# A decoder block on one core: queries and keys computed directly in turned layout, rotary partners by a VectorE shuffle

### Which function is being tuned?

```python
x = x + attn(layernorm(x), Wq, Wk, Wv, ...)      # the part the change acts on
x = x + xattn(layernorm(x), ctx, QW, KW, VW)
x = x + moe(layernorm(x), router_w, w1, v1, w2)

def attn(x, Wq, Wk, Wv, ...):                    # D=512, 16 query heads, 4 kv heads, 2 halves of DH=32
    q, k, v = x @ Wq, x @ Wk, x @ Wv             # 1024, 256 and 256 columns
    q1, q2 = rope(q[..., :32]), rope(q[..., 32:])   # o1 = x1*cos - x2*sin, o2 = x1*sin + x2*cos
    k1, k2 = rope(k[..., :32]), rope(k[..., 32:])
    a1 = softmax(q1 @ k1.T / sqrt(32) + causal)
    a2 = softmax(q2 @ k2.T / sqrt(32) + causal)
    out = (a1 - lam * a2) @ v
    out = groupnorm(out)                         # per sequence and head
    return out @ Wo
```

### What was edited?

The weight columns are reordered (values, keys, queries), and the operands of the query and key products are exchanged: the weights are now the stationary side and the turned input the moving side, so that queries and keys come out with features on partitions and tokens along the row. Each of five blocks (`rp0` to `rp3` queries, `rp4` keys) is two groups of four products of 256 columns; values stay as they were, in products of 256 columns. VectorE's stream shuffle brings each rotary partner (16 partitions away) into place, and the transposes and ScalarE's copies of them go. The row factors now vary along the row: they are written to DRAM, read back broadcast to all partitions, and GpSimd multiplies the cosine and sine tables with them once per round. The last query block's product stands at the round's end, after the first scores of the next sequence. In the opening the first weights are loaded first, the centring of the three weight parts uses banks 0 to 3 and is interleaved with the products, and TensorE no longer waits for the constants.

```diff
-            turns[s] ... ["qT3"] * s1, "kT", "qT0", "qT1", "qT2"
+            sums: ["v0", "rp4"], ["rp0", "qx0", "qx1"], ["rp1", "x0", "x1"], ["rp2", "x2"], ["v1", "x3"], ["vx1"], ["h0"], ["rp3", "h1"]
 # SyncE
-        sp.dma_start(xt[:, :, :], rows_of(x, 0)).then_inc(x_in, 16)
+        projection(0)
         sp.dma_start(tab[:, :], tabs).then_inc(consts_in, 16)
         sp.dma_start(col[:, :], cols).then_inc(consts_in, 16)
+        projection(1)
+        sp.dma_start(xT[:, :, :], xturn[0]).then_inc(xT_in, 16)
+        projection(2)
+        sp.dma_start(xt[:, :, :], rows_of(x, 0)).then_inc(x_in, 16)
...
+                sp.wait_ge(rooted[0], TT * (r + 2))
+                sp.dma_start(factors[0, :].rearrange("(t p) -> p t", p=P), rstd[:, 0:TT], allow_slow_non_contiguous=True).then_inc(factors_out, 16)
+                sp.wait_ge(factors_out, 16 * (r + 2))
+                sp.dma_start(rbc[:, :], factors.broadcast_to([P, T])).then_inc(factors_in, 16)
 # GpSimd
-                nc.gpsimd.tensor_tensor(qk[:, k // 3, lo:lo + n], rope1[:, k % 2, 0:n], rope2[:, k % 2, 0:n],
-                                        ALU.add).then_inc(rope_sum, 1)
+                if m < 4:
+                    a, b, to = rope1[:, m % 2, :, :], rope2[:, m % 2, :, :], qT[:, 2 * m:2 * m + 2, :]
+                    nc.gpsimd.tensor_tensor(b, b, sinr[:, :].unsqueeze(1).broadcast_to([P, 2, T]), ALU.mult).then_inc(sine_in, 1)
+                else:
+                    a, b, to = rope_k[:, 0, :, :], rope_k[:, 1, :, :], kT[:, :, :]
+                nc.gpsimd.tensor_tensor(to, a, b, ALU.add).then_inc(rope_sum, 1)
+            def tables():
+                pool.wait_ge(factors_in, 16 * (r + 2))
+                nc.gpsimd.tensor_tensor(cosr[:, :], tab[:, COS:COS + T], rbc[:, :], ALU.mult)
+                nc.gpsimd.tensor_tensor(sinr[:, :], tab[:, SIN:SIN + T], rbc[:, :], ALU.mult).then_inc(tabled, 1)
 # ScalarE
-            if s1:
-                halves(turns, "kT", kT[:, :, :])
-                halves(turns, "qT0", qT[:, 0:2, :])
...
 # VectorE, rope of one block (the three scalar_tensor_tensor of before go)
+                if m == 4:
+                    vec.stream_shuffle(rope_k[:, 1, :, :], src, OTHER)
+                    vec.scalar_tensor_tensor(out=rope_k[:, 0, :, :], in0=src, scalar=-SCALE, op0=ALU.mult, op1=ALU.mult, in1=cos)
+                    vec.scalar_tensor_tensor(out=rope_k[:, 1, :, :], in0=rope_k[:, 1, :, :], scalar=-SCALE, op0=ALU.mult, op1=ALU.mult, in1=sin)
+                else:
+                    vec.stream_shuffle(rope2[:, m % 2, :, :], src, OTHER)
+                    vec.tensor_tensor(rope1[:, m % 2, :, :], src, cos, ALU.mult).then_inc(freed, 1)
 # TensorE
-                product(("qa", "qb", "kv")[part] + str(t),
-                        [[(xT[:, c, t * P:(t + 1) * P], wqkv_sb[:, c, part * BANK:(part + 1) * BANK]) for c in range(KC)]])
+            def value(t):
+                product(f"v{t}", [[(xT[:, c, t * P:(t + 1) * P], wqkv_sb[:, c, 0:KV * HD]) for c in range(KC)]], KV * HD)
+            def rotary(b):
+                at = (KV * HD if b == 4 else BANK + 2 * P * b)
+                product(f"rp{b}", [[(wqkv_sb[:, c, at + u * P:at + (u + 1) * P], xT[:, c, :]) for c in range(KC)]
+                                   for u in range(2)], T)
...
-                pe.wait_ge(rope_sum, (r + 2) * (3 * TT))
-                turn("kT", [qk[:, t, (UNITS + g) * P:(UNITS + g + 1) * P] for g in range(2) for t in range(TT)])
-                turn_queries(0)
...
+                pe.wait_ge(rope_sum, (r + 1) * BLOCKS + 4)
                 scores([(0, 0)])
-                turn_queries(1)
             collect(7)
             if s1:
-                turn_queries(2)
-                turn_queries(3)
+                rotary(3)
             if s2:
                 pe.wait_ge(gstat, r + 1)
-                product("gmean", [[(heads, gmv[:, :, 0])]], UNITS)
+                ps, done = begin(pe, turns, "gmean")
+                mm(ps[:, 0:UNITS], heads, gmv[:, :, 0], True, True).then_inc(done, 1)
```

More of the change, by code:

```diff
@@ L24 @@
 NQKV = NQK + KV * HD
-ROPE_PARTS = [(0, 512), (512, 512), (1024, 256)]
+BLOCKS = 5
+OTHER = [d ^ DH // 2 for d in range(DH)]
 BANK = 512
@@ L162, in at, with build @@
         return self.nc.alloc_sbuf_tensor_at(name, shape, FP32, offset=self.base + offset)
-def build(nc, x, xturn, ctx, wqkv, wo, wx, wr, cols, tabs, wexp, out, table, toks):
+def build(nc, x, xturn, ctx, wqkv, wo, wx, wr, cols, tabs, wexp, out, table, toks, factors):
     with ExitStack() as stack:
@@ L175, in build @@
         with ExitStack() as st:
-            attention(nc, st, psum, place, x, xturn, ctx, wqkv, wo, wx, wr, cols, tabs, wexp, out, table, found, tab, w_slot, w_in)
+            attention(nc, st, psum, place, x, xturn, ctx, wqkv, wo, wx, wr, cols, tabs, wexp, out, table, factors, found, tab, w_slot, w_in)
         with ExitStack() as st:
@@ L192, in alone, with attention @@
     eng.nop(nofuse=True)
-def attention(nc, st, psum, place, x, xturn, ctx, wqkv, wo, wx, wr, cols, tabs, wexp, out, table, found, tab, w_slot, w_in):
+def attention(nc, st, psum, place, x, xturn, ctx, wqkv, wo, wx, wr, cols, tabs, wexp, out, table, factors, found, tab, w_slot, w_in):
     def sb(name, shape, dt=FP32):
@@ L200, in sem @@
         return st.enter_context(nc.semaphore(name))
-    slab = {name: place.at(name, shape, AT[name]) for name, shape in SLAB_PLAN if name not in ("pad", "spare")}
+    slab = {name: place.at(name, shape, AT[name]) for name, shape in SLAB_PLAN if name not in ("pad", "spare", "gap")}
     wqkv_sb, wo_sb, wx_sb = slab["wqkv_sb"], slab["wo_sb"], slab["wx_sb"]
@@ L216, in attention @@
     xt, ct, xn2, xT, part_sum = (slab[n] for n in ("xt", "ct", "xn2", "xT", "part"))
-    rope1, rope2, qk, qT, kT = (slab[n] for n in ("rope1", "rope2", "qk", "qT", "kT"))
+    rope1, rope2, rope_k, qT, kT = (slab[n] for n in ("rope1", "rope2", "rope_k", "qT", "kT"))
+    rbc, cosr, sinr = (slab[n] for n in ("rbc", "cosr", "sinr"))
     v, v_next, ex, diff, diffT = (slab[n] for n in ("v", "v_next", "ex", "diff", "diffT"))
@@ L361, in body @@
                 sp.dma_start(rows_of(table, r - 2), row[:, :, :]).then_inc(row_done, 16)
-            if 1 in rd.stages and more:
-                sp.wait_ge(measured[0], TT * (r + 2))
+            if 1 in rd.stages:
+                sp.wait_ge(rooted[0], TT * (r + 2))
                 alone(sp)
-                sp.dma_start(xt[:, :, :], rows_of(x, r + 2)).then_inc(x_in, 16)
-                bank, turn = sums["kv1"]
-                sp.wait_ge(full[bank], turn)
+                if rd.key != -1:
+                    sp.wait_ge(tabled, r + 1)
+                    alone(sp)
+                sp.dma_start(factors[0, :].rearrange("(t p) -> p t", p=P), rstd[:, 0:TT], allow_slow_non_contiguous=True).then_inc(factors_out, 16)
+                sp.wait_ge(factors_out, 16 * (r + 2))
                 alone(sp)
-                sp.dma_start(xT[:, :, :], xturn[bass.ds(r + 2, 1), :, :, :].rearrange("o p c t -> (o p) c t")).then_inc(xT_in, 16)
+                sp.dma_start(rbc[:, :], factors.broadcast_to([P, T])).then_inc(factors_in, 16)
+                if more:
+                    sp.dma_start(xt[:, :, :], rows_of(x, r + 2)).then_inc(x_in, 16)
             if 3 in rd.stages and 2 in rd.stages:
@@ L376, in body @@
                 sp.dma_start(ct[:, :, :], rows_of(ctx, r)).then_inc(ctx_in, 16)
+            if 1 in rd.stages and more:
+                bank, turn = sums["rp3"]
+                sp.wait_ge(full[bank], turn)
+                alone(sp)
+                sp.dma_start(xT[:, :, :], xturn[bass.ds(r + 2, 1), :, :, :].rearrange("o p c t -> (o p) c t")).then_inc(xT_in, 16)
             if 3 in rd.stages:
@@ L458, in body @@
                 if s1:
-                    for k in {2: [0, 1], 3: [2], 4: [3], 5: [4], 6: [5]}.get(s, []):
+                    if s == 2:
+                        tables()
+                    for k in {3: [0], 4: [1], 5: [2], 6: [4]}.get(s, []):
                         rope(k)
@@ L462, in body @@
                 root(1, r - 1, 2)
+            if s1:
+                rope(3)
+            if s3:
                 root(1, r - 1, 3)
             if s1:
-                emptied(pool, sums, "kv0")
-                emptied(pool, sums, "kv1")
+                emptied(pool, sums, "v0")
+                emptied(pool, sums, "v1")
                 if s2:
@@ L574, in body @@
                     for n in range(3):
-                        ps, freed = filled(act, sums, f"cp{n}")
-                        nc.scalar.copy(part_sum[:, n % 2, :], ps).then_inc(freed, 1)
+                        act.wait_ge(chunks_in, n + 1)
+                        nc.scalar.copy(part_sum[:, n % 2, :], psum[:, n % 2, :]).then_inc(part_in, 1)
+                    act.wait_ge(made, 3)
+                    nc.scalar.activation(lam[:, :], dots[:, :], ACT.Exp).then_inc(lam_exp, 1)
                 unit(0, gap0)
@@ L598, in body @@
```

(132 more changed lines are left out.)

102 lines of the change are left out of this document (33 added, 69 removed).

### What does the profiler show before the change?

One profiled execution on the slowest core, in us unless ns is written; L12 is line 12 of the kernel. 1 busy time (PEld: TensorE's weight loads), 2 busy tenths in 40 slices (PEclk: granted clock), 3 DMA queues, 4 the chain that ended last, 5 costly groups with the idle time before them and its releaser, 6 DMA issues. The chain is left out here.

```text
span 1821.7 us, 31003 instructions
## 1 busy us (share of the span) xinstructions
PE 1695.4 (93%) x9322; PEld 869.0 (48%) x9322; DVE 1292.4 (71%) x3638; ACT 856.6 (47%) x3014; POOL 702.7 (39%) x905
## 2 busy tenths in 40 slices
PE   6789999999999999999999999999999988489996
PEld 2444545455555555555555555555555444233332
DVE  4476787877777777778787878787878673665553
ACT  0464645455555555546464645464646451123221
POOL 2344444444444434343444444443434331124432
PEclk9789999999999999999999999999999989789998
DMA  5000111101010101010101010101000405399996
GB/s 210 18 24 12 36 37 36 36 35 36 35 36 35 36 24 47 23 47 23 47 23 47 23 47 23 47 23 47 23 36 12 193 12 231 104 349 374 375 367 189
DMA packets 47525, 153.88 MB, mean 84 GB/s; under 512 B 3888, under 2 KB 4144, under 8 KB 47216
## 3 DMA queue, kind: packets, MB, share of 16 engines
q1 hardware_dynamic: 40304, 135.41, 19.4%
q0 software_dynamic: 7168, 17.83, 4.1%
HBM read 126.47 MB, written 26.76 MB: 84 GB/s over the span
## 5 line engine op out<-in xcount | busy, mean ns | idle before, releaser
L432 POOL TENSOR_SCALAR ex<-ex,rden 128x128 f32<-128x128 f32 (+1 forms) x512 | 405.5, 809 | 526.5 <-DVE cmul L729 526.2
L490 ACT ACTIVATE ex<-psum,low 128x128 f32<-128x128 f32 (+1 forms) x1024 | 417.7, 423 | 397.8 <-DVE low L720 397.8
L1002 PE MATMUL psum<-wqkv_sb,xT 128*128 128x512 f32 x768 | 353.1, 604 | 1.8 <-DVE wqkv_sb L845 1.8
L720 DVE TENSOR_REDUCE low<-psum 128x2 f32<-128x256 f32 (+1 forms) x512 | 259.3, 548 | 74.1 <-PE psum L1035 74.1
L1002 PE MATMUL psum<-wo_sb,oT 128*128 128x512 f32 x512 | 228.0, 599 | 9.2 <-ACT pexp L530 4.7
L738 DVE SCALAR_TENSOR_TENSOR diff<-ex,cmul 128x128 f32<-128x128 f32 (+1 forms) x512 | 190.4, 432 | 40.3 <-POOL ex L432 40.1
L1002 PEld LDWEIGHTS psum<-wqkv_sb,xT 128*128 128x128 f32 x768 | 139.4, 191 | 154.9 <-issue 154.9
L490 ACT ACTIVATION_READ_ACCUMULATOR ex<-psum,low 128x1 f32 x1024 | 212.6, 208 | 0.0
L411 POOL TENSOR_SCALAR ve<-mv 128x1 f32<-128x1 f32 x96 | 21.8, 227 | 358.5 <-DVE mv L679 358.2
L498 ACT COPY diffT<-psum 128x384 f32<-128x384 f32 x256 | 111.3, 495 | 88.4 <-PE psum L1012 87.6
L1002 PEld LDWEIGHTS psum<-wo_sb,oT 128*128 128x128 f32 x512 | 95.4, 191 | 120.2 <-issue 113.6
(11 more groups left out here) (178 smaller groups left out, 2382.7 us busy)
## 6 DMA issues: line engine op xcount, KB each, us to landing
w_slot<-wexp SPq DMA_DIRECT2D x32, 1536.0 KB, 16.8
w_slot<-wexp SPq DMA_DIRECT2D x32, 768.0 KB, 18.6
table<-row SPq DMA_DIRECT2D x16, 576.0 KB, 2.9
xt<-x SPq DMA_DIRECT2D x16, 512.0 KB, 3.2
xT<-xturn SPq DMA_DIRECT2D x16, 512.0 KB, 3.2
ct<-ctx SPq DMA_DIRECT2D x16, 512.0 KB, 3.2
x<-x SPq DMA_DIRECT2D x16, 512.0 KB, 3.2
out<-x SPq DMA_DIRECT2D x16, 512.0 KB, 2.8
```

What stands on the lines that cost most here:

```text
L432: ins = nc.gpsimd.tensor_scalar(ex[:, j % 2, 2 * h, s], ex[:, j % 2, 2 * h, s], rden[:, j % 2, k:k + 1], None, ALU.mult)
L490: ins = nc.scalar.activation(ex[:, j % 2, q, s], psum[:, q, s], ACT.Exp, bias=low[:, j % 2, k:k + 1], scale=-1.0, accum_out=den[:, j % 2, ...
L720: ins = vec.tensor_reduce(low[:, j % 2, at:at + 2], psum[:, 2 * h:2 * h + 2, t * P:P + 2 * t * P], AX.X, ALU.min)
L1002: return nc.tensor.matmul(out_, lhsT, rhs, start=start, stop=stop)
```

### What were the times without the change?

| what | before |
|---|---|
| median of three runs | 1822.28 us |
| the profiled execution: its time, and its span | 1823.49 us, 1821.7 us |
| TensorE matmul (PE) busy | 1695.4 us, 93% |
| TensorE weight load (PEld) busy | 869.0 us, 48% |
| VectorE (DVE) busy | 1292.4 us, 71% |
| ScalarE (ACT) busy | 856.6 us, 47% |
| GpSimd (POOL) busy | 702.7 us, 39% |
| granted TensorE clock, mean | 0.97 of full |
| first matmul of the opening starts at | 8.41 us, after a wait for the first projection weights |
| one round of the loop (first projection of one round at 801.90 us to that of the next at 894.59 us) | 92.69 us |

### Faster or slower?

New time over old: 1.0745, so slower.

The changed kernel takes 1959.93 us (median of four runs, 1954.78 to 1962.76) against 1822.76 us of the kernel before on the same chip: a ratio of 1.0745, 95% interval 1.0731 to 1.0758. It is 137 us slower. The forecast was 42 us faster.

The account below looks back on a forecast made before the run. TensorE's own list was taken to bound the 16 rounds. From 1822 us, 39 us for the rounds and 5 us for the opening came off, giving 1778; 2 us for short waits made 1780 us, between 1766 and 1798 us.

Parts of the forecast that it names:

- between their being made and the first rotary block lie several microseconds of other work: Row factors passing through DRAM each round: other work of several microseconds lies before the first rotary block; no transfer time given.
- the rival: Late factors stall GpSimd and VectorE each round and TensorE starves: 4 us a round gives about 1835 us; slower had chance 0.07.
- a gain of 39 us in the rounds: TensorE's list in the rounds: about 2.6 us saved a round, exposed in 15 rounds, gives 39 us.
- the opening: Before the first scores: earlier weights, interleaved centring and one query block less give about 5 us, partly taken back by the factors.
- what shortens its list shortens the round: TensorE in the 16 rounds: its list is the bound; transposes and a wait removed, 3.3 us together, shorten each round.
- 2.6 us a round: TensorE each round: 3.3 us removed in transposes and wait, less 0.7 us for the 256-column products, leaves about 2.6 us.
- The price of the new product form: TensorE's projections in twelve groups of eight 256-column instructions: at most 1.1 us a round more, put at 0.7 us.
- the wait of 0.51 us for the group statistics: TensorE's wait for VectorE behind the transposes: the last query product will cover it, saving 0.51 us a round.
- VectorE's work on the rotary terms: VectorE each round: eighteen rotary instructions traded for five shuffles and six multiplications, about as much work.
- GpSimd's busy time: GpSimd each round: gains some 6 us of work, at a busy share of 39%.

### Why was the prediction wrong?

**The main cause.** The row factors of the layernorm, which now vary along the row, go through DRAM before GpSimd can multiply them into the cosine and sine tables. This way stands in front of the rotary work of every sequence and takes 13.7 us, from 878.56 us, when the factors are made, to 892.25 us, when they are back as a row. VectorE stood still for 6.28 us, the key block's PSUM bank came free late, TensorE waited 4.01 us for it, and the next product ran at a granted clock of 0.67 (5.41 us instead of 3.72). In the opening the same wait was 10.07 us. With a constant row in place of the factors the loss fell from 137.2 to 68.3 us; with the real factors sent earlier in the round, and both transfers still there, to 84.1 us, and the 15 middle rounds were, to some 6 us, as short as with the constant row (1454.1 and 1454.4 us, against 1494.7 us). Half of the loss is this way through DRAM.

**The step that failed first: "between their being made and the first rotary block lie several microseconds of other work".** The factors' way through DRAM was seen, and late factors were named as the way in which the time could end on the other side, at 1835 us for 4 us a round. But the transfers were not priced against the work that should hide them. That work was there: GpSimd had softmax shares ahead of the tables in its list until 890.31 us, 11.75 us after the factors were made. The write (some 8 us) and the read (5.5 us) needed 1.94 us more than that. The other 2.05 us of TensorE's wait stayed with the constant row, because the tables stand behind those shares; with the tables ahead of them 0.29 us were left. So an excess of 1.94 us lengthened a wait that the change has even without it, and with the clock's fall behind it the stretch between the third and the fourth score product of the round took 15.52 us, against 11.87 us in most rounds with the constant row and 9.73 us in the kernel before.

The size of the rival was right: 4.01 us of waiting in the round shown. Its time was not: 15 rounds of 4 us on top of 1780 us are 1840 us and not 1835, and 1780 us has in it a gain of 39 us in the rounds that no run shows, counts the opening as a gain, and has nothing for the clock or the moved context scores.

**The second step that failed: "what shortens its list shortens the round".** TensorE stood idle for 6.0 of 400 us in the rounds, so it was 98.5% busy, and that was read as TensorE setting the pace. But part of that work only filled the time in which it would have waited for another engine. The kernel before with 16 of its 20 transposes per round left out took 1865.68 us against 1824.48: 41 us more. The wait for VectorE's group statistics grew from 0.51 to 2.56 us, and the product behind it ran at a granted clock of 0.56 (6.36 us instead of 3.68). In the changed kernel the transposes of the keys and of the first queries are gone between the last score products and the first of the next sequence, and that stretch is 13.31 us against 13.29 us. With a 256-column product in place of a 512-column one between the last two score products the stretch stayed at 6.5 us, since the score product then waited 1.85 us for ScalarE. With the constant row and the last context-score product in its old place, only two of the nine stretches between the score products of a round are shorter than before by more than 0.1 us, by 0.48 and 0.16 us, where 2.6 us a round were forecast as a gain.

**A move that the prediction did not speak of.** The last product of the cross attention's scores went behind the values of the second tile, where its PSUM bank is held until VectorE has copied the attention output: a wait of 2.38 us a round, and for the product behind it 2.5 to 3.4 us instead of 1.88 us in seven of 13 rounds. Putting it back gave 14 us alone and 24 us with the constant row. Together with the factors this is 93 of the 137 us.

**What was right.** The price of the new product form: at most 0.09 us more was said for each group of eight 256-column instructions, and a block of two such groups takes 3.72 us against 3.60 us for eight of 512. The last query product does cover the wait of 0.51 us for the group statistics; TensorE does not wait there any more. But it takes longer than what went there: the stretch it stands in, from the first to the second score product of the next sequence, grew from 8.03 to 9.30 us. VectorE's work on the rotary terms stayed about equal (busy 1299.6 us in all against 1292.4), and GpSimd's busy time grew by 88 us over 16 rounds, 5.5 us each, where 6 were said.

**The opening.** Earlier weights brought the first matmul from 8.41 to 6.47 us, but the first scores came at 54.52 us instead of 47.45 us, where 5 us less were forecast. With the constant row they came at 43.00 us: the forecast held for the opening without the way through DRAM, which took back 11.5 us where the prediction said only "some".

**What stays open.** With the constant row, the context scores in their old place and the tables ahead of the shares, 42.3 us of loss are left. The traces put 1.26 us of each round into the last query block at the round's end and smaller parts into waits for VectorE. No run moved that block back or gave the key block's bank free earlier, so the cause of this part is argued and not shown.

### What carries over to other kernels?

An engine that is busy 98% of the time is not yet the bound: take one stretch between two points that all engines must pass, and ask how long the other engines' chain for it is. If it is as long, then what is taken out turns into waits, and what is put elsewhere costs in full. Work that covers a wait may even be worth more than its time: taken out, the wait comes into the open. A value that changes from a per-partition scalar to a row needs a way there, and the chain's start, not the transfer's length alone, decides the price: start it as early as its inputs allow. Give each new transfer in a chain its own price in microseconds, and set it against the work that is to hide it.

### What did the runs show of the hardware?

A write of 1 KB took longer than one of 576 KB. The factors' write, 256 separate 4-byte elements, held up SyncE for 124.4 us in 16 times, 7.8 us each, while the `table` write of 576 KB lands in 2.9 us (median). Part 2 of the profile's page has 8496 packets under 512 B, and 4144 with the constant row, which leaves out just this write: 272 more in each of 16 rounds, the 256 elements and 16 more. The Trainium skill, "DMA: Bandwidth & Descriptors", section "Rules for kernel authors", says that a last dimension that is not contiguous is lowered to one descriptor per element; the packets agree with it. No run here changed the write's form.

A wait of TensorE can cost twice, and not always. With the constant row, the same wait of 2.04 us was followed by 5.34 us for a block in one round and by 3.72 us in the next; between 200 and 1450 us it was 3.72 us nine times and 5.3 to 5.4 us four times. Behind the longer waits of the changed kernel, 3.1 to 4.9 us, all 12 blocks in that stretch were slow. From the timeline of TensorE with the constant row:

```profile
756.75 5.34 PE L1022 MATMUL psum<-xT,wqkv_sb 128*128 128x256 f32 x16 [2.04 <-DVE rope_k L731]
...
856.46 3.72 PE L1022 MATMUL psum<-xT,wqkv_sb 128*128 128x256 f32 x16 [2.04 <-DVE rope_k L731]
```

VectorE took longer where GpSimd's products of two tables ran beside it, both in SBUF. With the tables ahead of the shares, the timelines of GpSimd and VectorE read

```profile
829.02 0.82 POOL L445 TENSOR_TENSOR cosr<-tab,rbc 128x256 f32<-128x256 f32 x1
829.80 0.77 POOL L446 TENSOR_TENSOR sinr<-tab,rbc 128x256 f32<-128x256 f32 x1
...
828.91 2.34 DVE L759 SCALAR_TENSOR_TENSOR diff<-ex,cmul 128x128 f32<-128x128 f32 x4
```

and in the run that differs only in this order

```profile
835.00 0.72 POOL L445 TENSOR_TENSOR cosr<-tab,rbc 128x256 f32<-128x256 f32 x1
...
828.16 1.40 DVE L759 SCALAR_TENSOR_TENSOR diff<-ex,cmul 128x128 f32<-128x128 f32 x4
```

with nothing of the two beside each other. The Trainium skill, "SBUF — State Buffer", section "SBUF: two separate sides", calls the port pair that the two engines share an exclusive lock, also against a VectorE instruction with two SBUF inputs; the 0.94 us more for four such instructions agree with its direction, and no run here separates a lock from slower sharing.
